# A transformer block with a rotation: biases of v and fc2 moved into TensorE, v copied by ScalarE, part of each QR row moved to GpSimd

## The diff under test

The biases of v and fc2 are kept as a two-row tile `brow` (high and low part), and a matmul of two ones rows against it is put at the end of each accumulation group: two more for v and two more for fc2 in each sample. With the bias in PSUM, v is copied by ScalarE (`v_copy`) and `v_out` on VectorE and `x2_bias` on GpSimd are gone. In the QR row, the reciprocal (now a power of -1) and the scaled reflector `av` move from VectorE to GpSimd; `w_j` stays on VectorE but now needs only r_j, and `V` is written by a last copy on GpSimd. The places of the remaining calls in every engine's order are the same.

```diff
-        bv = sb("bv", [P128, D])
+        brow = sb("brow", [2, 2 * D], f32r)
-        bfc2 = sb("bfc2", [P128, D])
-        power = sb("power", [P128, 3])
+        power = sb("power", [P128, 4])
...
+        braw = sb("braw", [2, 2 * D + 2])
...
-            load(bv[:], t["b_v"].partition_broadcast(P128), S["bias_in"])
+            load(braw[:], t["b_rows"], S["bias_in"])
             load(bfc1[:], t["b_fc1"], S["bias_in"])
-            load(bfc2[:], t["b_fc2"].partition_broadcast(P128), S["bias_in"])
...
-            def mm7(out, lhsT, rhs):
+            def mm7(out, lhsT, rhs, bias=None):
                 for kb in range(FB):
                     mm3(out, (lhsT[0](kb), lhsT[1](kb)), (rhs[0](kb), rhs[1](kb)), kb == 0, False)
-                return mm(out, lhsT[0](FB), rhs[0](FB), False, True)
+                return mm(out, lhsT[0](FB), rhs[0](FB), False, bias is None) if bias is None else \
+                    (mm(out, lhsT[0](FB), rhs[0](FB), False, False), mm(out, ones_r[:, 0:P128], bias, False, True))[1]
...
-            def v(n):
-                for tt in range(NT):
+            def v(n, tiles=range(NT)):
+                for tt in tiles:
                     mm7(bank[:, tt, 0:D], (lambda kb: h1_hi[:, kb, tt * P128:(tt + 1) * P128],
                                            lambda kb: h1_lo[:, kb, tt * P128:(tt + 1) * P128]),
-                        (lambda kb: wqkv_hi[:, kb, 2 * D:3 * D], lambda kb: wqkv_lo[:, kb, 2 * D:3 * D])) \
+                        (lambda kb: wqkv_hi[:, kb, 2 * D:3 * D], lambda kb: wqkv_lo[:, kb, 2 * D:3 * D]), brow[:, 0:D]) \
...
                                                   g_lo[:, k, tt * P128:(tt + 1) * P128]),
-                               (wfc2_hi[:, k, :], wfc2_lo[:, k, :]), k == 0, k == FT - 1)
+                               (wfc2_hi[:, k, :], wfc2_lo[:, k, :]), k == 0, False)
+                    if k == FT - 1:
+                        last = mm(bank[:, tt, 0:D], ones_r[:, 0:P128], brow[:, D:2 * D], False, True)
                 last.then_inc(S["fc2k_pe"], 1)
...
             exp_round(0)
+            pe.wait_ge(S["rows_out"], 1)
             v(0)
...
+            def v_copy(n, tt):
+                act.wait_ge(S["v_pe"], n * NT + tt + 1)
+                act.activation(v_aug[:, tt, :, 0:HD], bank[:, tt, 0:D].rearrange("p (h d) -> p h d", d=HD),
+                               ACT.Copy).then_inc(S["v_out"], 1)
+
...
                 pivot_row(n, 0, 7)
                 qk(n, range(4, 6))
+                for tt in range(NT):
+                    v_copy(n, tt)
                 h2(i)
                 gelu(i, n)
...
-            act.wait_ge(S["bias_in"], 16 * 5)
+            act.wait_ge(S["bias_in"], 16 * 4)
             qk(0, range(2))
             pivot_row(0, 0, 7)
             qk(0, range(2, 6))
+            for tt in range(NT):
+                v_copy(0, tt)
...
                 pool.wait_ge(S["sr_out"], n * QR_STEPS + (k + 1))
                 glink(n, k, 1, pool.tensor_tensor(root_j, SR[:, j], power[0:KP, 0:1], ALU.pow))
                 pool.wait_ge(S["sign_out"], n * QR_STEPS + (k + 1))
-                glink(n, k, 2, pool.tensor_tensor(r_j, root_j, sign_j, ALU.mult))
-                pool.tensor_tensor(t_j, SR[:, bass.ds(n * QR_STEPS + (R + k), 1)], r_j, ALU.mult)
+                pool.tensor_tensor(r_j, root_j, sign_j, ALU.mult).then_inc(S["r_out"], 1)
+                pool.wait_ge(S["r_out"], n * QR_STEPS + (k + 1))
+                glink(n, k, 2, pool.tensor_tensor(t_j, SR[:, bass.ds(n * QR_STEPS + (R + k), 1)], r_j, ALU.mult))
+                pool.tensor_tensor(beta, power[0:KP, 2:3], t_j, ALU.subtract)
                 glink(n, k, 3, pool.tensor_tensor(a2[:], a_j[:, 0:KB], r_j.to_broadcast([KP, KB]), ALU.mult))
-                pool.tensor_tensor(beta, power[0:KP, 2:3], t_j, ALU.subtract)
-                pool.tensor_tensor(V[:, :, j], picks[:, KB:2 * KB, j], a2[:].unsqueeze(2),
-                                   ALU.subtract).then_inc(S["v_out_j"], 1)
-
-            def x2_bias(n):
-
-                pool.wait_ge(S["gate_in"], (n + 1) * 16)
-                pool.tensor_tensor(gb2[:], gate_bc[:, D:2 * D], bfc2[:], ALU.mult).then_inc(S["gb2_out"], 1)
-                pool.wait_ge(S["gb2_out"], n + 1)
-
-                pool.wait_ge(S["xn2"], (n + 1) * NT)
-                pool.tensor_tensor(xb[:], xb[:], gb2[:].unsqueeze(1).to_broadcast([P128, NT, D]),
-                                   ALU.add).then_inc(S["x2b_out"], 1)
+                pool.tensor_tensor(inv, beta, power[0:KP, 3:4], ALU.pow)
+                glink(n, k, 4, pool.tensor_tensor(a2[:].unsqueeze(2), picks[:, KB:2 * KB, j], a2[:].unsqueeze(2), ALU.subtract))
+                glink(n, k, 5, pool.tensor_tensor(av[:], a2[:], inv.to_broadcast([KP, KB]), ALU.mult))
+                pool.tensor_copy(V[:, :, j], a2[:].unsqueeze(2)).then_inc(S["v_out_j"], 1)
             def g_low(n, j):
                 pool.wait_ge(S["ghi_out"], n * FT + j + 1)
...
                 reflector(n, 0)
-                x2_bias(i)
                 for j in range(FT):
...
             def qr_row(n, k):
-                first = n * (QR_STEPS * LINKS) + k * LINKS
-
+
+                dve.wait_ge(S["r_out"], n * QR_STEPS + (k + 1))
+                dve.scalar_tensor_tensor(w_j[:], SR[:, 0:R], r_j, SR[:, R:2 * R], ALU.mult,
+                                         ALU.subtract).then_inc(S["w_out"], 1)
+                dve.wait_ge(S["w_out"], n * QR_STEPS + (k + 1))
                 dve.wait_ge(S["v_out_j"], n * QR_STEPS + (k + 1))
-                dve.reciprocal(inv, beta).then_inc(S["qr_link"], 1)
-                dve.scalar_tensor_tensor(w_j[:], SR[:, 0:R], r_j, SR[:, R:2 * R], ALU.mult, ALU.subtract)
-                dve.wait_ge(S["qr_link"], first + 1)
-                dve.tensor_scalar(av[:].unsqueeze(2), V[:, :, bass.ds(n * QR_STEPS + k, 1)], inv, None,
-                                  ALU.mult).then_inc(S["qr_link"], 1)
-                dve.wait_ge(S["qr_link"], first + 2)
                 for kb in range(KB):
                     last = dve.scalar_tensor_tensor(Pc[:, kb, :], w_j[:], av[:, kb:kb + 1], Pc[:, kb, :], ALU.mult, ALU.add)
                 last.then_inc(S["qr_link"], 1)
-                dve.wait_ge(S["qr_link"], first + 3)
+                dve.wait_ge(S["qr_link"], n * QR_STEPS + (k + 1))
                 if isinstance(n, int) and n * QR_STEPS + k == R - 1:
...
-            def v_out(n):
-                for tt in range(NT):
-                    dve.wait_ge(S["v_pe"], n * NT + tt + 1)
-                    dve.tensor_tensor(v_aug[:, tt, :, 0:HD], bank[:, tt, 0:D].rearrange("p (h d) -> p h d", d=HD),
-                                      bv[:].rearrange("p (h d) -> p h d", d=HD), ALU.add).then_inc(S["v_out"], 1)
-
...
-                dve.wait_ge(S["x2b_out"], n + 1)
...
                 h2_low(i)
-                v_out(n)
                 square(i * PER_SAMPLE_SQ)
...
-            dve.wait_ge(S["bias_in"], 16 * 5)
+            dve.wait_ge(S["bias_in"], 16 * 4)
+            link(dve.tensor_copy(brow[:], braw[:, 0:2 * D]))
+            link(dve.tensor_scalar(braw[:, 0:2 * D], braw[:, 0:2 * D], braw[:, 2 * D + 1:2 * D + 2], None, ALU.mult))
+            dve.scalar_tensor_tensor(brow[:], brow[:].bitcast(f32), braw[:, 2 * D:2 * D + 1], braw[:, 0:2 * D],
+                                     ALU.mult, ALU.add).then_inc(S["rows_out"], 1)
...
             exp_round(0)
-            v_out(0)
             for k in range(1, EXP_ROUNDS):
...
-    o["b_v"] = np.ascontiguousarray(b_qkv[2 * D:])
+    rows = np.concatenate([b_qkv[2 * D:], np.asarray(a["L0_cond_b_fc2"])])
+    o["b_rows"] = np.stack([np.concatenate([rows, [1.0, 0.0]]), np.concatenate([rows, [-1.0, 1.0]])]).astype(f)
...
```

More of the change, by code:

```diff
@@ L146, in build @@
         gate_bc = sb("gate_bc", [P128, 2 * D])
-        gb2 = sb("gb2", [P128, D])
         gated = sb("gated", [P128, 2, D])
@@ L176, in build @@
         link setup_done skew_pe v_copied xt_zero xt_in skew_out exp_pe exp_out keep_out passed passed_pe passed_pool
-        pivot_out row_pe sr_out sign_out g_link v_out_j qr_link fac_pe fac_out
+        pivot_out row_pe sr_out sign_out r_out w_out g_link v_out_j qr_link fac_pe fac_out
         xa_in xb_in x3_stored gate_in
@@ L181, in build @@
         st_pe prob_out pv_pe o_out sums_pe inv_out bc_pe nrm_out proj_pe gated1 x2_out
-        gb2_out x2b_out fc1_pe gelu_out ghi_out glo_out fc2k_pe gated2 x3_out
+        rows_out fc1_pe gelu_out ghi_out glo_out fc2k_pe gated2 x3_out
         fin_in t3_pe x3t_out x3t_rest z_pe z_out rot_pe y_out"""
@@ L942, in _ @@
             root_j, sign_j, r_j, t_j, beta, inv = (qs[:, c:c + 1] for c in range(6))
-            G_LINKS = 3
+            G_LINKS = 5
             def glink(n, k, at, ins):
@@ L1030, in _ @@
             pool.memset(power[:, 2:3], 0.25)
+            pool.memset(power[:, 3:4], -1.0)
             pool.memset(power[:, 1:2], 0.5).then_inc(S["pool_set"], 1)
@@ L1041, in _ @@
```

(3 more changed lines are left out.)

## What the kernel has to compute

```python
# block, per sample
x = x + gate_a * (softmax(q @ k.T * 18**-0.5) @ v @ w_proj + b_proj)   # q,k,v = h @ w_qkv + b_qkv
x = x + gate_f * (gelu(h2 @ w_fc1 + b_fc1) @ w_fc2 + b_fc2)            # h, h2: modulated layer norms
# rotation
U, _ = qr(P)                       # P: 288 x 64, one for all samples
Rot = expm(A(silu(cond) @ W.T + b))  # a skew 64 x 64 matrix per sample
y = x + ((x @ U) @ Rot - x @ U) @ U.T
```

## The kernel as it stood

| what | value |
|---|---|
| time, median of 3 runs | 648.1 us (638.93 to 653.29) |
| the profiled execution's own time | 643.16 us |
| its span in the profile | 640.5 us |
| mean granted clock of TensorE | 0.917 of full speed |
| TensorE matmul (PE) busy | 559.7 us (87%) |
| TensorE weight load (PEld) busy | 469.4 us (73%) |
| VectorE (DVE) busy | 396.6 us (62%) |
| ScalarE (ACT) busy | 236.8 us (37%) |
| GpSimd (POOL) busy | 207.9 us (32%) |
| chain that ended last, by engine | PE 51%, DVE 22%, issue 11%, DMA 6%, POOL 4% |

### Profiler output for the unedited kernel

How to read it: one execution, slowest core, us unless ns; L and a number is a source line. 1 busy time by engine, 2 the same in 40 slices (tenths; PEclk the granted TensorE clock), 3 DMA queues, 4 the chain that set the end, 5 groups by cost and what they waited for, 6 DMA issues and landing times.

```text
span 640.5 us, 15091 instructions
## 1 busy us (share of the span) xinstructions
PE 559.7 (87%) x5064; PEld 469.4 (73%) x5064; DVE 396.6 (62%) x1173; ACT 236.8 (37%) x454; POOL 207.9 (32%) x569
## 2 busy tenths in 40 slices
PE   5887979979997899799979997999799989958997
PEld 5526867769777888688769776977698779847754
DVE  2546762676558855785587558755876588454353
ACT  2421025232624462336233623363436343604221
POOL 1000212243334533443344334433444344322200
PEclk9998556987998999899988999899989999997999
DMA  8943300230034012301230024003400330140012
GB/s 245 335 140 102 90 3 2 75 94 2 31 84 111 0 41 80 102 0 34 84 105 0 29 84 111 0 20 92 110 1 3 102 102 1 41 148 1 1 45 103
DMA packets 34270, 44.06 MB, mean 69 GB/s; under 512 B 4866, under 2 KB 27250, under 8 KB 33858
## 3 DMA queue, kind: packets, MB, share of 16 engines
q1 hardware_dynamic: 34082, 43.61, 23.2%
q10 hardware_dynamic: 160, 0.08, 0.0%
HBM read 19.98 MB, written 4.52 MB: 38 GB/s over the span
## 4 chain that ended last, share of the span: by engine, by line
PE 51%; DVE 22%; issue 11%; DMA 6%; POOL 4%; SPq 2%; DVEq 1%; ACT 1%; POOLq 1%
PE bank L327 48%; DVE Pc L1134 4%; DVE rowmax L1258 3%; DMA q_st<-nm_lo 2%; DVE h L1209 2%; PE bank L475 2%; DMA gates<-in_b_gate 2%; DVE av L1130 1%; DMA wskew<-in_w_skew 1%; DVE w_j L1128 1%; DVE xb L1288 1%; DVE gated L1286 1%; DVE h_lo L1236 1%; POOL rstd L939 1%; PE bank L466 1%
## 5 line engine op out<-in xcount | busy, mean ns | idle before, releaser
L1258 DVE TENSOR_REDUCE rowmax<-bank 128x2 f32<-128x512 f32 x128 | 85.8, 689 | 29.1 <-PE bank L327 28.0
L954 POOL TENSOR_TENSOR qs<-SR,power 96x1 f32<-96x1 f32 x64 | 35.0, 547 | 153.4 <-ACT SR L820 152.7
L975 POOL TENSOR_TENSOR g_lo<-g,g_hi 128x256 fp32r<-128x256 f32 x72 | 52.5, 729 | 90.1 <-ACT g_hi L868 89.5
L327 PE MATMUL bank<-k_st,q_st 72*128 72x256 f32 x256 | 64.4, 347 | 18.8 <-DVE rowmax L1258 9.4
L327 PE MATMUL bank<-h_hi,wfc_hi 128*128 128x256 f32 x216 | 65.2, 307 | 10.2 <-DVE h_hi L1240 10.2
L865 ACT ACTIVATE g<-bank,bfc 128x256 f32<-128x256 f32 x72 | 34.1, 473 | 104.3 <-PE bank L327 104.3
L831 ACT ACTIVATE probs<-bank 128x1024 f32<-128x1024 f32 x64 | 63.0, 1021 | 13.3 <-PE bank L327 12.7
L327 PEld LDWEIGHTS bank<-k_st,q_st 72*128 72x128 f32 x256 | 46.5, 228 | 26.3 <-DVE rowmax L1258 14.8
L327 PE MATMUL bank<-Pc,a_j 96*96 96x64 f32 x512 | 60.7, 268 | 5.1 <-DVE a_j L1141 3.5
L327 PEld LDWEIGHTS bank<-Pc,a_j 96*96 96x96 f32 x512 | 56.9, 183 | 9.5 <-DVE a_j L1141 5.2
L327 PEld LDWEIGHTS bank<-h_hi,wfc_hi 128*128 128x128 f32 x216 | 45.2, 212 | 11.8 <-issue 9.6
(11 more groups left out here) (190 smaller groups left out, 1242.8 us busy)
## 6 DMA issues: line engine op xcount, KB each, us to landing
wskew<-in_w_skew SPq DMA_DIRECT2D x10, 288.0 KB, 3.6
q_st<-qk_hi SPq DMA_DIRECT2D x32, 90.0 KB
q_st<-qk_lo SPq DMA_DIRECT2D x32, 90.0 KB
k_st<-qk_hi SPq DMA_DIRECT2D x32, 90.0 KB
k_st<-qk_lo SPq DMA_DIRECT2D x32, 90.0 KB
xa<-in_x SPq DMA_DIRECT2D x8, 288.0 KB, 2.9
xb<-in_x SPq DMA_DIRECT2D x8, 288.0 KB, 3.0
gate_bc<-gate_scratch SPq DMA_DIRECT2D x8, 288.0 KB, 3.6
```

The costliest lines, as they stand in the source:

```text
L327: return pe.matmul(out, lhsT, rhs, start=start, stop=stop)
L954: glink(n, k, 1, pool.tensor_tensor(root_j, SR[:, j], power[0:KP, 0:1], ALU.pow))
L975: pool.tensor_tensor(g_lo[:, j, :], g32[:, j % NG, :], g_hi[:, j, :].bitcast(f32), ALU.subtract).then_inc(S["glo_out"], 1)
L1258: dve.tensor_reduce(rowmax[:, :, h], bank[:, 4 + h % 2, :].rearrange("p (t m) -> p t m", t=NT), AX.X, ALU.max).then_inc(S["max_out"], 1)
```

## A guess before measuring

TensorE and VectorE were taken to bound the kernel in turn; -1.5 + 1.9 = +0.4 us a sample, +3 us in all, against about 1 us saved in setup and a few tenths elsewhere, gave 648 us, range 638 to 658.

## On the chip

New time over old: 1.070, so slower.

| | before | after |
|---|---|---|
| time, median of 4 runs | 644.6 us (638.93 to 653.29) | 690.2 us (681.99 to 700.69) |
| span of the profiled execution | 640.5 us | 687.2 us |
| mean granted clock of TensorE | 0.917 | 0.882 |
| VectorE / GpSimd busy | 396.6 / 207.9 us | 379.5 / 252.6 us |
| chain that ended last: PE, DVE, POOL | 51%, 22%, 4% | 44%, 16%, 14% |

The ratio is 1.070 (95% interval 1.052 to 1.087): 7% slower. VectorE does less, and the kernel takes longer; GpSimd's share of the chain more than tripled.

What follows compares the result with a forecast made beforehand.

Steps and rivals of the forecast that it cites:

- no measurable change: Whole kernel: called the likeliest outcome; within 2% of the time before had chance 0.77, slower by over 2% 0.14.
- The cost of the longer row: QR row: the first Pc update comes about 0.4 us later in three exposed rows a sample, together 1.6 us.
- a surcharge: QR row: more than 0.4 us later where VectorE had gone through the part from V to Pc faster.
- The row on which the 0.4 us was worked out: QR row of the old trace: r_j to V 1.12 us, V to the first Pc update read as 1.28 us.
- The length of GpSimd's chain: QR row, r_j to V: six linked stages for three, one a second power, some 2.6 us for 1.12 us.
- The bias matmuls: End of fc2: two added matmuls cost less than 2 x 0.316 us, say 0.26 us pipelined.
- Those of v: Bias matmuls of v: they fall into a wait for the norm.
- What was to be gained on VectorE: Before the early row maxima: VectorE arrives about 1.6 us earlier a sample, of which TensorE can take about 1.5 us.
- The low parts of h2: VectorE, 0.614 us on average: without the fc2 bias addition on GpSimd beside them, an estimated 0.4 us saved.
- The setup: Loads before the first sample: about 1 us saved in all.
- strongest way to the slower side: QR rows: six or seven a sample wait 0.6 to 1 us each for GpSimd's chain, some 25 us more: 670 us.

## Looking back

### Why the prediction was wrong

The kernel became 7% slower, 690.2 us, where no measurable change was forecast: 648 us, with a range up to 658. The main cause is the new QR row. In a row GpSimd works from r_j to the reflector V, VectorE then updates the matrix Pc in three instructions and picks the next column, and TensorE waits for that column. Rows k = 1 to 7 of a sample, from ScalarE's copy of the row to the next pick, took 35.8 us together in place of 30.1 us, and a sample became as much longer, 69.6 in place of 63.9 us. With the QR row alone put back the kernel took 641.6 us (ratio 0.997 to the kernel before); with the QR row alone changed it took 688.6 us (1.071).

- **The cost of the longer row is the step that failed.** The sum took three rows a sample (k = 2, 3 and 7) at about 0.4 us more each, 1.6 us with a surcharge. Measured are 5.7 us over rows 1 to 7 (means of samples 1 to 7). About 2.7 us of it lie on the way from r_j to the first Pc update, which the forecast had for fewer rows, and 2.8 us in the three Pc updates, for which it had nothing. On the way, rows 4, 6 and 7 alone became 0.75 us longer each (1.73 to 2.48 us), as reciprocal, `w_j` and `av` had taken VectorE only 0.6 us there. The row on which the 0.4 us was worked out was also read wrongly: it took the start of the second Pc update (346.14) for that of the first (345.94), and in that row `w_j` ran beside g_lo, GpSimd's next large operation. VectorE waited for V in 55 of 64 rows after the change, in 31 before. A kernel with the old QR row and one unused power put into GpSimd's chain was 5.7% slower than without it, most of that by the longer way itself.
- **The length of GpSimd's chain was nearly right, what followed V was not.** From r_j to V's end 2.6 us were forecast; 362.77 to 365.15 is 2.38 us. But Pc was taken to go on at its old pace. Now Pc follows V at once, and so does GpSimd's next large operation: the three updates take 1.0 to 1.7 us beside g_lo in rows 1 to 3 (1.24 us in the mean), 1.7 to 1.9 us beside the addition to x in row 5, and 0.67 us where nothing runs beside them. Before, the same g_lo fell on `w_j`. With GpSimd held back after each row until Pc was done, the ratio fell from 1.070 to 1.025: some 29 us. About 18 us remained over the kernel with the row put back; there the way is longer still, and the collisions with Pc are gone. The Trainium skill, "SBUF — State Buffer", section "Who interferes with whom", says that a VectorE instruction with two SBUF inputs contends with a GpSimd instruction that reads SBUF. The trace agrees: `w_j` and Pc have two such inputs, and they take 0.70 us (0.27 us alone) and 1.06 us (0.67 us alone, three updates) beside g_lo.
- **The bias matmuls were mis-sized.** The pair of fc2 was put at 0.26 us by the pipelined step of its neighbours. A two-row matmul between full-height ones adds 0.42 us, so the pair costs 0.84 us. Those of v show the same steps; they were forecast to fall into a wait, and how much of them does was not measured. With the QR row put back and the same bias in tiles of 128 rows the kernel is 1.1% faster than with two rows.
- **What was to be gained on VectorE came.** The low parts of h2 fell from 614 to 413 ns, the forecast 0.4 us a sample, and from the last h32 of h2 (`h` in the rows of VectorE) to the first row maximum it is 2.75 us in place of 3.94 us: 1.2 us, where 1.6 us were forecast. With the row put back TensorE's weight loads for the scores wait 6.3 us for the row maxima (14.8 us before), and a sample takes 63.1 us (63.9 us before), net of the two-row matmuls. The gain was far smaller than the loss.
- **The setup gave nothing.** About 1 us less was expected from its smaller loads; the first negated maxima come at 94.1 us in place of 88.7 us. With the QR row alone changed it is 93.7 us, so the first sample's rows bring most of it; with the QR row put back it is 90.2 us, and what these 1.5 us come from is not shown.
- **The clock was not in the sum.** The mean granted clock fell from 0.917 to 0.882. Within the one trace of the changed kernel, a sample at 0.95 took 67.0 us (64.6 to 64.9 us before at the same clock), and those at 0.90 took 69.2 to 71.8 us. So a good part of the loss arrives as half-speed stretches of TensorE (0.5 of full speed, 1.2 of 2.4 GHz). A low clock alone doesn't make the loss: one execution of the kernel before had 0.894 and took 654.8 us, one of the changed kernel 0.895 and 691.3 us. That TensorE's longer waits (15.4 in place of 3.5 us for the next column) lower the clock would fit, but no run shows it, and the 29 and 18 us above each contain their part of it.

The prediction's strongest way to the slower side, six or seven rows of each sample waiting for the longer GpSimd chain, named half of the mechanism, with 25 us and 670 us. The collision with the Pc updates and the clock were missing from it.

### What to carry to other kernels

When work moves from one in-order engine to another, compare the whole way from the step's input to its output, and ask of each repetition whether its slack covers the difference; the waits of the old trace show only the rows that are late already (31 of 64 here, 55 after). Then look at what the receiving engine does next: finishing later shifts its following large operation onto other instructions, here from `w_j` to three Pc updates. Give a bias that is folded into a matmul group the height of its neighbours: here two rows in place of 128 cost 0.29 us more for each matmul (0.42 against 0.13 us).

### What the runs showed of the hardware

A matmul with two weight rows between others of 128 rows took a step of 0.55 us in place of 0.13 us (0.42 us more) at full clock, though its weights load in 181 ns and those of 128 rows in 188 ns; with zeros up to 128 rows it took the ordinary step. The Trainium skill, "TensorE: Matmul & The Clock Gate", section "Part 3: Packing small matmuls — row/col tiling", says that a weight load overlaps matmuls in flight only when the row group differs; a few lines above it names the background weight buffer as another way. Here the first sentence doesn't hold: loads of 188 ns among full-height matmuls of the same rows start 0.13 us apart, each beside the matmul before it, and it is the two-row load, and the load behind it, that start only with their own matmul. The measurement decides.

A GpSimd operation on one column of 96 partitions takes 0.19 us, a power 0.55 us, and a link to the next one, with its semaphore, makes the step of a small one about 0.37 us; the six linked steps of the new chain, one of them a power, are 2.4 us from r_j to V's end. VectorE needed 0.6 us from V's end to the first Pc update for reciprocal, `w_j` and `av` with nothing beside them.

VectorE instructions on 96x64 elements with two inputs in SBUF took longer beside a GpSimd operation that reads two tiles of 128x256: `w_j` from 0.27 to 0.70 us beside a g_lo of 0.72 us, three Pc updates from 0.67 to 1.06 us beside one of 0.73 us.
